# Two chunks of a masked relu sum filled without u and taken as maxima on VectorE

### What is the reference?

```python
def reference(x, adj, W1, b1, W2, b2):
    F = x.shape[-1]
    mask = (adj > 0.0).astype(x.dtype)
    W1a, W1b = (W1[:F], W1[F:])
    xj_proj = x @ W1a
    diff = x[:, :, None, :] - x[:, None, :, :]
    h = jax.nn.relu(xj_proj[:, :, None, :] + diff @ W1b + b1)
    hm = jnp.einsum('bjkh,bjk->bjh', h, mask)
    deg = jnp.sum(mask, axis=-1)
    x = _layernorm(x + hm @ W2 + deg[..., None] * b2, axis=-1)
    return x
```

### What does the change do?

- Chunks 2 and 5 (BARE) are filled with v alone, without u. VectorE writes max(v, -u) of them into two relu buffers, which GpSimd adds as it added the relus of chunks 3 and 5. As relu(u + v) = u + max(v, -u), eight times u is missing from each node's sum; it is put back through the matrix `centre`, to which 8 times w_uv's u part times W2 is added once, early on.
- Chunk 3 keeps its buffer's sums as before, and is taken by VectorE in place of chunk 2. Chunk 5 no longer keeps any, so one subtraction of pick matrices per four graphs is gone. ScalarE is left with the relus of chunks 1 and 7.
- put_u is gone. ScalarE stores -u in place of u.
- In ScalarE's order the high and low parts of the next graph's u and v each stand one chunk earlier. On VectorE number_slots moves from (gi, c) = (1, 0) to (0, 8), and assign_lanes from (2, 0) to (1, 8).
- pick_lanes is four tensor_scalar operations of 128x512 in place of one tensor_tensor of 128x2048.

```diff
-    BY_ACT = (1, 3, 5, 7)
-    BY_DVE = (0, 2, 4, 6, 8)
+    BY_ACT = (1, 7)
+    BY_DVE = (0, 3, 4, 6, 8)
+    BARE = (2, 5)
     SET = (0, 1, 4, 6, 8)
-    PUT = 2
-    KEPT = (3, 5)
+    KEPT = (3,)
-    PICK_ORDER = (0, 1, 2, 3, -3, 4, 5, -5, 6, 8)
-    PICK_AT = ((1, 5), (1, 7), (2, 1), (2, 3), (2, 5), (2, 7), (3, 1), (3, 3), (3, 7), (4, 3))
+    PICK_ORDER = (0, 1, 2, 3, -3, 4, 5, 6, 8)
+    PICK_AT = ((1, 7), (2, 1), (2, 3), (2, 5), (2, 7), (3, 1), (3, 3), (3, 7), (4, 3))
...
 # ScalarE, one graph
                     take_relu(b, 1)
-                    set_u(b, q, 4)
...
                         copy_x_t(b + 1, p_next, gi_next)
-                    take_relu(b, 3)
+                    set_u(b, q, 4)
+                    if more:
+                        high_part(b + 1, 1 - q)
                     set_u(b, q, 6)
                     if more:
-                        high_part(b + 1, 1 - q)
-                    take_relu(b, 5)
+                        low_part(b + 1, 1 - q)
                     set_u(b, q, 8)
-                    if more:
-                        low_part(b + 1, 1 - q)
...
 # VectorE
-            def put_u(b, q):
-
-                dve.wait_ge(u_done, b + 1)
-                wait(dve, sum_done, ND * b)
-                dve.wait_ge(o_acc, OC * b + 1)
-                nc.vector.tensor_copy(D[buffer(PUT)][:, :, 0:H],
-                                      u[q][:].unsqueeze(1).to_broadcast([P, CS, H])).then_inc(u_put, 1)
...
-                nc.vector.tensor_tensor(pick[p][:, LANES * CS:LANES * CS + CS],
-                                        slot_l[:].unsqueeze(1).to_broadcast([P, CS, G * N]),
-                                        slot_ones[:].unsqueeze(2).to_broadcast([P, CS, G * N]),
-                                        ALU.is_equal).then_inc(lanes_picked, 1)
+                for s in range(CS):
+                    nc.vector.tensor_scalar(pick[p][:, LANES * CS + s], slot_l[:], float(BASE + 1 + s), None,
+                                            ALU.is_equal).then_inc(lanes_picked, 1)
...
+            def bare_chunk(b, q, c):
+                dve.wait_ge(D_ready, C * b + c + 1)
+                dve.wait_ge(u_done, b + 1)
+                wait(dve, added, ADDS * (b - 1) + (2, 4)[BARE.index(c)])
+                nc.vector.tensor_tensor(relu[:, NA + BARE.index(c)], D[buffer(c)][:, :, 0:H],
+                                        minus_u[q][:].unsqueeze(1).to_broadcast([P, CS, H]),
+                                        ALU.max).then_inc(bare_done, 1)
...
-                        if later and (gi, c) == (1, 0):
+                        if later and (gi, c) == (0, 8):
                             number_slots(n + 1, 1 - p)
...
-                        if later and (gi, c) == (2, 0):
+                        if later and (gi, c) == (1, 8):
                             assign_lanes(n + 1, 1 - p)
...
                     beyond(b, q, p, gi)
-                    if among(1, b, B):
-                        put_u(b + 1, 1 - q)
...
 # TensorE
-                pe.matmul(pv[:, 0:O], x_t[gi][0:F], centre[:], start=True, stop=False)
+                pe.matmul(pv[:, 0:O], x_t[gi][:], centre[:], start=True, stop=False)
...
+            def add_v_alone(d, q, p, gi, first):
+                for k in range(BANKS):
+                    for s in range(PER_BANK):
+                        one_hot = pick[p][:, first + PER_BANK * k + s, gi * N:(gi + 1) * N]
+                        for t in range(2):
+                            last = pe.matmul(d[:, PER_BANK * k + s, 0:H], one_hot, uv[q][:, t, H:2 * H],
+                                             start=s == 0 and t == 0, stop=s == PER_BANK - 1 and t == 1,
+                                             skip_group_check=True)
+                return last
```

More of the change, by code:

```diff
@@ L60, in gnn_layer @@
     ADDS = 9
-    CONSTS = 17 + CS + OC
+    CONSTS = 17 + OC
     TOP = 2.0 ** -13
@@ L82, in gnn_layer @@
         node = sb("node", [P, 1], F32)
-        slot_ones = sb("slot_ones", [P, CS], BF16)
         quarter_b = sb("quarter_b", [P, P], BF16)
@@ L95, in gnn_layer @@
         w2_mean = sb("w2_mean", [P, 2], F32)
-        centre = sb("centre", [F, F], F32)
+        centre = sb("centre", [F + 1, F], F32)
+        w_ut = sb("w_ut", [HH, 2, F + 1], F32)
         eps = sb("eps", [P, 1], F32)
@@ L130, in gnn_layer @@
         x_t = [sb(f"x_t{g}", [F + 1, N], F32) for g in range(G)]
-        u = [sb(f"u{q}", [P, H], F32) for q in range(2)]
+        minus_u = [sb(f"minus_u{q}", [P, H], F32) for q in range(2)]
         uv = [sb(f"uv{q}", [P, 2, 2 * H], F16) for q in range(2)]
         empty = sb("empty", [P, H], F32)
-        relu = sb("relu", [P, NA, CS, H], F32)
+        relu = sb("relu", [P, NA + len(BARE), CS, H], F32)
         run = [sb(f"run{q}", [P, CS, H], F32) for q in range(2)]
@@ L156, in gnn_layer @@
         w2_centred = sem("w2_centred")
+        w_ut_ready = sem("w_ut_ready")
+        w_ut_done = sem("w_ut_done")
+        u_back_ready = sem("u_back_ready")
+        centre_done = sem("centre_done")
         adj_in_s = [sem("adj_in_s0"), sem("adj_in_s1")]
@@ L197, in gnn_layer @@
         u_set = sem("u_set")
-        u_put = sem("u_put")
+        bare_done = sem("bare_done")
         relu_done = sem("relu_done")
@@ L304, in _ @@
             nc.gpsimd.memset(w2_mean[:], 0.0).then_inc(pool_const, 1)
-            nc.gpsimd.memset(chunks_b[:], float(BASE // CS)).then_inc(pool_const, 1)
-            for s in range(CS):
-                nc.gpsimd.memset(slot_ones[:, s:s + 1], float(BASE + 1 + s)).then_inc(pool_const, 1)
+            nc.gpsimd.memset(chunks_b[:], -float(BASE // CS)).then_inc(pool_const, 1)
             for m in range(OC):
                 nc.gpsimd.memset(limits[:, :, m], float(BASE + m * CS)).then_inc(pool_const, 1)
-            pool.wait_ge(pool_const, 11 + CS + OC)
+            pool.wait_ge(pool_const, 11 + OC)
             nc.gpsimd.affine_select(out=ident[:], in_=ident[:], compare_op=ALU.not_equal, fill=1.0, base=0,
@@ L329, in add_pairs @@
             def add_pairs(b):
-                pool.wait_ge(relu_done, NA * b + 2)
+                pool.wait_ge(relu_done, NA * b + 1)
+                pool.wait_ge(bare_done, 2 * b + 1)
                 wait(pool, added, ADDS * b)
                 for part in (slice(0, 2), slice(2, 4)):
-                    nc.gpsimd.tensor_tensor(total[:, part], relu[:, 0, part], relu[:, 1, part], ALU.add).then_inc(added, 1)
+                    nc.gpsimd.tensor_tensor(total[:, part], relu[:, 0, part], relu[:, NA, part], ALU.add).then_inc(added, 1)
             def add_third(b):
-                pool.wait_ge(relu_done, NA * b + 3)
+                pool.wait_ge(bare_done, 2 * b + 2)
                 pool.wait_ge(added, ADDS * b + 2)
                 for part in (slice(0, 2), slice(2, 4)):
-                    nc.gpsimd.tensor_tensor(total[:, part], total[:, part], relu[:, 2, part], ALU.add).then_inc(added, 1)
+                    nc.gpsimd.tensor_tensor(total[:, part], total[:, part], relu[:, NA + 1, part], ALU.add).then_inc(added, 1)
                 pool.wait_ge(added, ADDS * b + 4)
@@ L343, in add_lanes @@
             def add_lanes(b, q):
-                pool.wait_ge(relu_done, NA * b + 4)
+                pool.wait_ge(relu_done, NA * b + 2)
                 wait(pool, h_t_ready, b - 1)
-                nc.gpsimd.tensor_tensor(half_l[q][:], relu[:, 3, 0:2], relu[:, 3, 2:4], ALU.add).then_inc(added, 1)
+                nc.gpsimd.tensor_tensor(half_l[q][:], relu[:, 1, 0:2], relu[:, 1, 2:4], ALU.add).then_inc(added, 1)
             def add_run(b, q, p, gi):
@@ L396, in set_u @@
                     wait(act, relu_done, NA * (b - 1) + BY_ACT.index(C - 2) + 1)
+                elif c - 3 in BARE:
+                    act.wait_ge(bare_done, 2 * b + BARE.index(c - 3) + 1)
+                elif c - 3 in BY_DVE:
+                    act.wait_ge(sum_done, ND * b + BY_DVE.index(c - 3) + 1)
                 else:
                     act.wait_ge(relu_done, NA * b + BY_ACT.index(c - 3) + 1)
-                nc.scalar.activation(D[buffer(c)][:, :, 0:H], u[q][:].unsqueeze(1).to_broadcast([P, CS, H]),
-                                     ACT.Copy).then_inc(u_set, 1)
+                nc.scalar.activation(D[buffer(c)][:, :, 0:H], minus_u[q][:].unsqueeze(1).to_broadcast([P, CS, H]),
+                                     ACT.Copy, scale=-1.0).then_inc(u_set, 1)
             def take_relu(b, c):
@@ L404, in take_relu @@
                 act.wait_ge(D_ready, C * b + c + 1)
-                wait(act, added, ADDS * (b - 1) + (2, 2, 4, 6)[k])
+                wait(act, added, ADDS * (b - 1) + (2, 6)[k])
                 nc.scalar.activation(relu[:, k], D[buffer(c)][:, :, 0:H], ACT.Relu).then_inc(relu_done, 1)
@@ L417, in high_part @@
                 nc.scalar.activation(uv[q][:, 0, 0:2 * H], pa[:, 0:2 * H], ACT.Copy).then_inc(high_done, 1)
-                wait(act, u_put, b - 1)
```

(93 more changed lines are left out.)

### What does the profiler show before the change?

How to read it: one execution, slowest core, us unless ns; L and a number is a source line. 1 busy time by engine, 2 the same in 40 slices (tenths; PEclk the granted TensorE clock), 3 DMA queues, 4 the chain that set the end, 5 groups by cost and what they waited for, 6 DMA issues and landing times.

```text
span 1605.4 us, 43554 instructions
## 1 busy us (share of the span) xinstructions
PE 1406.1 (88%) x13257; PEld 1170.7 (73%) x13257; DVE 1339.3 (83%) x2195; ACT 1310.7 (82%) x2529; POOL 1214.7 (76%) x1233
## 2 busy tenths in 40 slices
PE   4988989988888988888888898888988888898897
PEld 3777777777777777777777777777777777777776
DVE  6888888888888888888888889888888888888884
ACT  3888888888888888888888888888888888888786
POOL 2878788777788677877777887777777778877786
PEclk9999999999999999999999999999999999999998
DMA  1000000000000000000000000000000000000000
GB/s 30 6 15 12 14 14 14 7 11 14 14 13 8 11 13 14 14 15 7 10 14 14 14 7 14 11 13 14 14 7 11 14 14 13 9 14 10 8 5 6
DMA packets 52778, 19.46 MB, mean 12 GB/s; under 512 B 36099, under 2 KB 52612, under 8 KB 52612
## 3 DMA queue, kind: packets, MB, share of 16 engines
q1 hardware_dynamic: 52612, 16.94, 4.2%
HBM read 12.73 MB, written 4.19 MB: 11 GB/s over the span
## 4 chain that ended last, share of the span: by engine, by line
PE 28%; ACT 25%; issue 24%; DVE 17%; POOL 3%; DVEq 1%; ACTq 1%; SPq 0%; POOLq 0%; DMA 0%
PE D L905 15%; ACT relu L406 12%; DVE run L667 7%; ACT D L399 3%; PE pv L889 3%; PE pv L890 2%; ACT uv L423 2%; ACT uv L417 2%; PE pv L891 2%; PE pa L865 1%; DVE lane L633 1%; DVE mask L570 1%; POOL total L339 1%; DVE slot L597 1%; DVE above L579 1%
## 5 line engine op out<-in xcount | busy, mean ns | idle before, releaser
L905 PE MATMUL D<-uv,pick 128*128 128x192 f16 x9216 | 930.8, 247 | 73.0 <-ACT D L399 24.9
L905 PEld LDWEIGHTS D<-uv,pick 128*128 128x128 bf16 x9216 | 769.0, 99 | 191.6 <-issue 87.2
L667 DVE SCALAR_TENSOR_TENSOR run<-D,run 128x768 f32<-128x768 f32 x512 | 486.3, 950 | 113.1 <-PE D L905 112.5
L406 ACT ACTIVATE relu<-D 128x768 f32<-128x768 f32 x512 | 412.6, 806 | 198.0 <-PE D L905 177.3
L399 ACT ACTIVATE D<-u 128x768 f32<-128x768 f32 x640 | 519.8, 812 | 60.7 <-DVE run L667 38.1
L333 POOL TENSOR_TENSOR total<-relu 128x384 f32<-128x384 f32 x256 | 272.8, 1086 | 224.0 <-ACT relu L406 223.7
L339 POOL TENSOR_TENSOR total<-total,relu 128x384 f32<-128x384 f32 x256 | 287.8, 1144 | 55.8 <-ACT relu L406 51.1
L650 DVE TENSOR_SCALAR pick<-slot 128x2048 bf16<-128x2048 bf16 x256 | 218.4, 854 | 0.0
L346 POOL TENSOR_TENSOR half_l<-relu 128x384 f32<-128x384 f32 x128 | 127.7, 998 | 58.5 <-ACT relu L406 58.5
L341 POOL TENSOR_TENSOR half<-total 128x384 f32<-128x384 f32 x128 | 162.2, 1267 | 10.0
L591 DVE COPY D<-u 128x768 f32<-128x768 f32 x128 | 123.0, 961 | 46.1 <-DVEq L713 37.9
(11 more groups left out here) (134 smaller groups left out, 1658.5 us busy)
## 6 DMA issues: line engine op xcount, KB each, us to landing
adj_in<-in_adj_dram SPq DMA_DIRECT2D x32, 256.0 KB, 2.9
x_in<-in_x_dram SPq DMA_DIRECT2D x32, 128.0 KB, 2.2
out_dram<-y SPq DMA_DIRECT2D x128, 32.0 KB, 1.4
w1a<-in_L_gnn_W_dram SPq DMA_DIRECT2D x1, 48.0 KB
w1b<-in_L_gnn_W_dram SPq DMA_DIRECT2D x1, 48.0 KB
w_top<-in_L_gnn_W_dram SPq DMA_DIRECT2D x1, 24.0 KB
w_low<-in_L_gnn_W_dram SPq DMA_DIRECT2D x1, 24.0 KB
w_uv<-in_L_gnn_b_dram SPq DMA_DIRECT2D x1, 0.8 KB
```

What stands on the lines that cost most here:

```text
L406: nc.scalar.activation(relu[:, k], D[buffer(c)][:, :, 0:H], ACT.Relu).then_inc(relu_done, 1)
L667: return nc.vector.scalar_tensor_tensor(out=run[q][:], in0=D[buffer(c)][:, :, 0:H], scalar=0.0, in1=with_, op0=ALU.max, op1=op)
L905: last = pe.matmul(d[:, PER_BANK * k + s, 0:H], one_hot, uv[q][:, t, H:2 * H], start=False, stop=not alone and s == PER_BANK - 1 and t == ...
```

### How fast was the old version?

| | |
|---|---|
| time, median of 3 runs | 1614.62 us (1614.1 to 1618.18) |
| time of the profiled execution | 1607.2 us, span 1605.4 us |
| TensorE matmul (PE) busy | 1406.1 us, 88%, 13257 instructions |
| TensorE weight load (PEld) busy | 1170.7 us, 73% |
| VectorE (DVE) busy | 1339.3 us, 83%, 2195 instructions |
| ScalarE (ACT) busy | 1310.7 us, 82%, 2529 instructions |
| GpSimd (POOL) busy | 1214.7 us, 76%, 1233 instructions |
| chain that ended last | PE 28%, ACT 25%, issue 24%, DVE 17%, POOL 3% |

### What was expected?

TensorE was taken to set the pace, so only its 199 us of idle time could come back: about 75 us regained less about 25 us of new waits, 50 us gained, 1614.6 to about 1564 us, range 1525 to 1612.

### Did it help?

The edit cost 3.3% of the run time.

The kernel after takes 1668.76 us (median of 4 runs, 1665.59 to 1672.97), the kernel before 1615.32 us in the same comparison: 1.033 of the time before, 95% interval 1.0301 to 1.0358. It is 53 us slower; 50 us faster was forecast. The two profiled executions took 1607.2 and 1670.12 us, so their rows lie 63 us apart.

A forecast was written before the change was run, and what follows sets the result against it.

The forecast's parts named there:

- What the change takes off TensorE's path: TensorE's waits behind ScalarE and VectorE steps: half to two thirds of 123 us expected back, about 75 us.
- VectorE's balance: VectorE's work: put_u 123 us, subtractions 52 us and perhaps half of 75.1 us go, maxima come; about +30 us.
- The 256 maxima: New VectorE work, estimated at about 243 us from run sums of the same shape at 950 ns.
- The step that failed: TensorE's waits behind VectorE's sums, 14.1 us, should grow by about 25 us with chunks 2 to 6 through VectorE.
- The prediction's own two numbers: Chunks 2 to 6 in a row: some 950 ns each on VectorE against TensorE's 0.81 us per chunk, picks in between.
- The strongest way to the other side: VectorE, with seven of nine chunks and picks, sets the pace; its waits on TensorE stay; about 1630 us.
- the chance of 0.13 for a slower kernel: Whole kernel slower by over 0.3%: 0.13, against 0.80 for faster by over 0.3% and 0.07 for within 0.3%.

### Why was the prediction wrong?

The main cause: the change gives VectorE one take of a chunk too many, and puts it in front of what the others wait for. With chunk 5 alone given back to ScalarE (u filled in and relu taken there), and everything else of the change kept, the kernel took 1535.0 us against 1668.8 us: chunk 5 on VectorE costs 134 us, and without it the change would have been 4.6% faster than the kernel before.

- **What the change takes off TensorE's path** was forecast as about 75 us, of 123 us of waits behind ScalarE's low part, fills and u copy and behind VectorE's lanes, slot numbers and put_u. Right in kind: all of these but the fills went, 98.1 us before and 0.9 us after, more than forecast. The moved steps, the earlier high and low parts and the split lane picks alone, put into the kernel before, took it from 1610.2 to 1567.8 us (executions of 1548.9 to 1575.8 us).
- **VectorE's balance** was put at +30 us and measured +84 us (1339.3 to 1423.3 us). The 256 maxima took 242.6 us, as estimated from the sums. What was missed: operations on SBUF that met GpSimd's additions more often. Of the 96 slot copies 93 ran while GpSimd was idle before, and 93 met an operation of GpSimd's after. They went from 22.1 to 57.5 us, the picks from 218.4 to 236.5 us and the masks from 22.6 to 31.3 us, 62 us in all for the same work.
- **The step that failed** was the charge of only 25 us, which no sum of the prediction leads to, for new waits behind VectorE's sums once chunks 2 to 6 all go through VectorE. TensorE's waits that appeared or grew came to 180 us. Those for VectorE's sums alone grew by 17 us, from 14.6 to 31.7 us, less than the 25 that were charged. The rest was left out: 68 us more behind ScalarE's fills (24.9 to 92.6 us), 25 and 20 us behind the scale steps and the mask on VectorE, 23 us behind ScalarE's lane mask, 14 us at the loop's turns. The largest does not even name VectorE: ScalarE waited 209.4 us for VectorE's maxima, and TensorE for ScalarE. The prediction's own two numbers warned of it: 950 ns for a take on VectorE against 0.81 us for a chunk on TensorE is 0.7 us for five chunks in a row, or some 90 us over 128 graphs (an estimate). The sums' waits for TensorE, 112.5 us before and 19.0 us after, were by their size the slack that the new work went into; VectorE's other idle time was not filled by it (its wait for ScalarE's square root grew from 60.6 to 76.5 us).
- **That it is VectorE's queue and not the longer round trip** is shown from four sides (the rival was that a buffer's longer way through fill, take and refill costs the time, whatever else VectorE does). With pick matrices left out (229 us less VectorE work, the round trip untouched) the kernel after fell by 101 us, while the kernel before, with 264 us less VectorE work, took 1628.0 us against 1610.2 us, not less. By the longer way, chunk 5 back on ScalarE, with one fill more, should have made it slower, and it took 134 us off. With half of chunk 5's maximum left out, and every wait kept, the kernel after fell by 58 us for 59 us of work. And one unread maximum per graph, put into the 1535.0 us kernel where VectorE had taken chunk 5, raised it to 1636.6 us.
- **The strongest way to the other side**, as the prediction named it, was this one: VectorE as the pace-setter at about 1630 us. That VectorE paces the kernel is what happened, and 39 us slower than named there; one part of it did not, that VectorE's waits for TensorE stay: they fell from 117.4 to 59.6 us. It stood in the chance of 0.13 for a slower kernel, which one outcome can't judge.
- **Open** is how the 134 us split further. The unread maximum gave back 102 us of them; the rest would be the place of chunk 5's release before ScalarE's fills and the longer gaps at the loop's turns (35.4 us against 25.9 us) with the lower mean clock (0.98 against 0.993), but no run parts these.

The Trainium skill, Perfetto Trace Analysis, section Optimizing Scalar/DVE Operations, says that moving some work to ScalarE may make sense where VectorE is saturated; the run with chunk 5 on ScalarE agrees, 1535.0 us against 1668.8 us, although ScalarE was busy for 160 us more.

### What carries over to other kernels?

When work moves between engines, compare the busy shares of the giver and the taker, and ask what stands behind the new operation in the taker's queue: here the exchange paid for one chunk, where VectorE took a maximum for the put_u that it gave up and its busy time hardly changed (1312.5 and 1317.8 us; the kernel took 1567.8 us without it and 1535.0 us with it), and cost 8% for the second (1668.8 us), which put 105 us more on VectorE. An engine that works in order and gives buffers back can be the pace-setter at 85% busy, as VectorE was here, and its delay then shows as a wait for the engine behind it, so the chain must be followed two steps. Measure such a suspicion with an operation of the same size that nobody reads, or with half of one.

### What did the runs show of the hardware?

**VectorE's operations from SBUF took longer beside GpSimd's.** The three slot copies of four graphs (128x512 bf16) took 0.69 us together in the kernel before, in a gap of GpSimd's (its work ends at 832.58 and goes on at 834.83), and 2.31 us in the kernel after, where GpSimd was adding. The timeline of before, then of after:

```profile
833.49 0.69 DVE L603 TENSOR_SCALAR slot<-slot 128x512 bf16<-128x512 bf16 x3
834.83 1.95 POOL L333 TENSOR_TENSOR total<-relu 128x384 f32<-128x384 f32 x2 [2.25 <-ACT relu L406]
```

```profile
810.23 2.31 DVE L610 TENSOR_SCALAR slot<-slot 128x512 bf16<-128x512 bf16 x3
810.39 2.00 POOL L337 TENSOR_TENSOR total<-relu 128x384 f32<-128x384 f32 x2
```

In the kernel before such a copy took 273 to 297 ns in all 96 cases, 93 of them with GpSimd idle. In the kernel after it took 273 to 275 ns in the 3 cases with GpSimd idle, and 282 to 1117 ns in the 93 that met an operation of GpSimd's. The picks (128x2048 bf16) took 680 to 692 ns with GpSimd idle (37 of 256) and up to 1526 ns beside it. The maxima that read PSUM and one SBUF tile took 940 to 959 ns in all 256 cases, on average 947 ns beside GpSimd (163) and 948 ns without it (93). The unread maximum, which reads two SBUF tiles, took 1179 ns on average and 957 ns in the one case with GpSimd idle. GpSimd's busy time rose from 1219.5 to 1308.5 us with it.

The Trainium skill, SBUF — State Buffer, section SBUF: two separate sides, says that VectorE and GpSimd share one pair of ports as an exclusive lock: whichever starts first holds it for a whole instruction, VectorE in its fast modes or with two SBUF inputs (the latter only against a GpSimd operation that reads SBUF). These rows agree with it: the copies (up to 1117 ns) and the maximum from two SBUF tiles (1179 against 949 ns) were held up, the maxima from PSUM were not.

**TensorE's clock fell at long gaps.** At a turn of the loop TensorE stood for 2.77 us (843.36 to 846.13) in the kernel after, and the granted clock of the next stretch was 0.66, so for a part of it the lower of the two levels (1.2 and 2.4 GHz). Windows of the kernel after, then one of the kernel before:

```profile
843.00:846.00 3.00, 0.36 (x4) 0.15 (x2) 1.04 (x2) 1.36 (x4) 2.84 (x5) 1.00 0.05 11
846.00:851.00 5.00, 4.87 (x37) 4.73 (x38) 2.93 (x8) 1.76 (x3) 0.78 (x2) 0.66 0.20 56
851.00:856.00 5.00, 4.89 (x49) 3.87 (x46) 4.89 (x9) 2.56 (x5) 2.22 (x3) 1.00 0.00 0
```

```profile
816.00:820.00 4.00, 3.52 (x37) 3.30 (x38) 3.65 (x4) 1.87 (x3) 2.01 (x3) 1.00 0.29 78
```

In the kernel before the gap at the like place was 1.51 us (814.97 to 816.48) and the clock stayed at 1.00. The other turns say the same, with one exception: in the kernel after the 13 gaps were 2.39 to 3.13 us, and at all but one of them (2.47 us) the clock fell; in the kernel before 12 were 1.25 to 1.77 us, and it stayed up, and one was 3.06 us, and the next 5 us had a clock of 0.66. Over the span the mean clock was 0.98 in the kernel after against 0.995. The kernel before with few picks shows the same, 0.978 and longer gaps, which goes with its 1% of more time; why the gaps grew when VectorE had less to do was not tried.
